# Dense filler products, value products and weight foldings moved on TensorE, and the last expert finished in two halves

## The diff under test

- `turn` takes a bank as filler, and then issues one dense product of 256 columns between each two transposes. The first turns (both batches), batch 0 of the second, and the second half of the third turn use it.
- More dense products ahead of these turns: 4 to 5, 1 to 2, 8 to 11 and 1 to 2. Three new ones stand between the second and the third group of scores.
- `v1(0)`, the first value product of batch 0, moves from between two down products to behind the last down product, and `v1(1)` follows it.
- The foldings 2 and 3 move from ahead of the last turn to the two sides of the wait for `h_ready`. Dense products stand beside the foldings that stay, and the 20 dense products around `h_ready` become 12. Copies of foldings 2 and 3 move on ScalarE to behind the tanh of `h`. Banks are renamed for it.
- The last expert's addition, the statistics and the power go in two halves of two tiles instead of one group of four.

```diff
@@ -326,8 +326,8 @@
...
-        V_BANK, ZZ_BANK, R_BANK, U_BANK, BASE_BANK, DOT_BANK, HV_BANK = (7, 7, 1, 2), (3, 4), (5, 6), 0, 7, 3, ((2, 4), (1, 1))
-        WH_BANK = (4, 5, 1, 2)
+        V_BANK, ZZ_BANK, R_BANK, U_BANK, BASE_BANK, DOT_BANK, HV_BANK = (7, 2, 1, 2), (3, 4), (5, 6), 0, 7, 3, ((2, 4), (1, 1))
+        WH_BANK = (4, 5, 0, 1)
...
@@ -448,13 +448,16 @@
...
                 rstd_half(h)
-            rstds(2)
+            rstd(2, 0)
+            for n in range(2):
+                tiles = slice(T_OWN + 2 * n, T_OWN + 2 * n + 2)
+                rsqrt(rs[:, tiles], ve[:, tiles], var_ready, 6 + n, rstd_ready)
             mine = slice(T_OWN, T_OWN + TB)
             rsqrt(r1[:, mine], ve1[:, mine], y_arg, 1, rms_ready)
-            for n, tiles in ((7, slice(T_OWN, T_OWN + 1)), (8, slice(T_OWN + 1, T_OWN + TB))):
+            for n, tiles in ((8, slice(T_OWN, T_OWN + 1)), (9, slice(T_OWN + 1, T_OWN + TB))):
                 rsqrt(rs[:, tiles], ve[:, tiles], var_ready, n, rstd_ready)
-            rsqrt(rs[:, 0:1], ve[:, 0:1], var_ready, 9, rstd_ready)
+            rsqrt(rs[:, 0:1], ve[:, 0:1], var_ready, 10, rstd_ready)
             pool.wait_ge(zb_ready, 1)
...
@@ -663,13 +666,11 @@
...
             weigh(2 * NE - 2)
+            begin_em()
             v_out(0)
-            begin_em()
+            v_out(1)
             heads_in(0)
             heads_in(1)
-            v_out(1)
-            heads_in(2)
-            heads_in(3)
             def mix(l):
...
@@ -707,6 +708,8 @@
...
             act.activation(warm[:, :], ones[:, 0:1], ACT.Exp)
+            heads_in(2)
+            heads_in(3)
...
@@ -764,16 +767,18 @@
...
-            def stream(o, n):
+            def stream(o, n, width=SEQ):
                 for _ in range(n):
-                    mm(B(o), dense[:, 0:P], dense[:, :], start=True, stop=True)
+                    mm(B(o)[:, 0:width], dense[:, 0:P], dense[:, 0:width], start=True, stop=True)
...
-            def turn(k, tiles=range(NT)):
+            def turn(k, tiles=range(NT), filler=None):
                 for t in tiles:
+                    if filler is not None and t > tiles[0]:
+                        stream(filler, 1, 2 * P)
                     pe.wait_ge(z_ready, NT * k + t + 1)
...
@@ -813,20 +818,20 @@
...
-            stream(4, 4)
-            turn(0, range(TB))
+            stream(4, 5)
+            turn(0, range(TB), 4)
             context_keys()
-            stream(4, 1)
-            turn(0, range(TB, NT))
+            stream(4, 2)
+            turn(0, range(TB, NT), 4)
             outputs(0)
...
             value_rows(1)
-            stream(6, 8)
-            turn(1, range(TB))
-            stream(6, 1)
+            stream(6, 11)
+            turn(1, range(TB), 6)
+            stream(6, 2)
...
@@ -1010,13 +1015,14 @@
...
                     pe.wait_ge(rest_copied, 2)
-                if n == 1:
-                    pe.wait_ge(v_done, 1)
+                if n == 3:
+                    pe.wait_ge(v_done, 2)
                 mm(B(V_BANK[n]), w_mid[:, M_V + P * c:M_V + P * c + P], xT[:, SEQ * b:SEQ * b + SEQ], start=True, stop=True).then_inc(v_ready, 1)
...
             scores0(1)
+            stream(1, 3)
             scores0(2)
...
@@ -1084,8 +1090,9 @@
...
                     turn(2, range(TB))
-                if n == NE + 5:
-                    v1(0)
+            v1(0)
+            v1(1)
+
             def fold_heads(n):
...
@@ -1097,14 +1104,12 @@
...
             fold_heads(0)
+            stream(3, 2)
             fold_heads(1)
-            v1(1)
-            fold_heads(2)
-            fold_heads(3)
-            pe.wait_ge(v_done, 2)
-            turn(2, range(TB, NT))
-            pe.wait_ge(wh_copied, 4)
-            stream(4, 6)
+            stream(3, 3)
+            pe.wait_ge(v_done, 1)
+            turn(2, range(TB, NT), 3)
+            stream(3, 4)
...
@@ -1137,6 +1142,7 @@
...
             z1(0)
+            pe.wait_ge(wh_copied, 2)
             r1_(0)
...
@@ -1153,9 +1159,12 @@
...
             pe.wait_ge(base_done, 1)
-            stream(5, 8)
+            pe.wait_ge(u_sum, 1)
+            fold_heads(2)
+            stream(5, 2)
             pe.wait_ge(h_ready, 1)
-            stream(5, 12)
+            fold_heads(3)
+            stream(5, 10)
...
@@ -1169,6 +1178,7 @@
...
             turn_keys(B(3), (0,))
+            stream(5, 1)
             pe.wait_ge(xT_ready, 3)
...
@@ -1568,15 +1578,29 @@
...
                 dve.wait_ge(dn_used, n)
-                for i in range(TB):
-                    t = T_OWN + i
-                    ins = dve.scalar_tensor_tensor(X[:, t, :], B(DOWN_BANK[n % 2])[:, P * i:P * i + P], gate[:, t, n % NE:n % NE + 1],
-                                                   X[:, t, :], ALU.mult, ALU.add)
-                ins.then_inc(dn_used, 1)
-            dve.wait_ge(dn_used, 2 * NE)
-            variances(2, 1, 1.0 + EPS, EPS * EPS)
+                for k in range(2):
+                    tiles = (T_OWN + 2 * k, T_OWN + 2 * k + 1)
+                    for t in tiles:
+                        i = t - T_OWN
+                        ins = dve.scalar_tensor_tensor(X[:, t, :], B(DOWN_BANK[n % 2])[:, P * i:P * i + P], gate[:, t, n % NE:n % NE + 1],
+                                                       X[:, t, :], ALU.mult, ALU.add)
+                    if k == 1:
+                        ins.then_inc(dn_used, 1)
+                        dve.wait_ge(dn_used, 2 * NE)
+                    else:
+                        link(ins)
+                    for t in tiles:
+                        ins = dve.bn_stats(st[:, t, :], X[:, t, :])
+                    link(ins)
+                    for t in tiles:
+                        ins = dve.bn_aggr(mv[:, t, :], st[:, t, :])
+                    link(ins)
+                    dve.tensor_scalar(ve[:, tiles[0]:tiles[0] + 2], mv[:, tiles[0]:tiles[0] + 2, 1], 1.0 + EPS, EPS * EPS,
+                                      ALU.mult, ALU.add).then_inc(var_ready, 1)
             dve.tensor_scalar(ve1[:, :], mv[:, :, 1], EPS, None, ALU.add).then_inc(y_arg, 1)
-            normal(2, 1)
+            for t in range(T_OWN, T_OWN + TB):
+                dve.wait_ge(rstd_ready, 6 + (t - T_OWN) // 2)
+                dve.tensor_scalar(Z[:, t, :], X[:, t, :], mv[:, t, 0:1], rs[:, t:t + 1], ALU.subtract, ALU.mult).then_inc(z_ready, 1)
             dve.wait_ge(em_begun, 1)
...
@@ -1664,7 +1688,7 @@
...
                 t = T_OWN + i
-                dve.wait_ge(rstd_ready, 7 if i == 0 else 8)
+                dve.wait_ge(rstd_ready, 8 if i == 0 else 9)
                 dve.tensor_scalar(Z[:, t, :], X[:, t, :], mv[:, t, 0:1], rs[:, t:t + 1], ALU.subtract, ALU.mult).then_inc(z_ready, 1)
...
@@ -1713,7 +1737,7 @@
...
             link(dve.tensor_reduce(am[:, 0:1], Z[:, 0, :], AX.X, ALU.max, apply_absolute_value=True))
-            dve.wait_ge(rstd_ready, 9)
+            dve.wait_ge(rstd_ready, 10)
             link(dve.tensor_scalar(am[:, 0:1], am[:, 0:1], rs[:, 0:1], EPS, ALU.mult, ALU.max))
...
```

## What the kernel has to compute

```python
x = x + _L0_attn_ref(_layernorm(x), ...)           # decaying scan, RMS norm, output product
x = x + _L0_xattn_ref(_layernorm(x), ctx_1024, ...) # 16 heads of width 8
x = x + _L0_ffn_ref(_layernorm(x), ...)
x = x + _L1_attn_ref(_layernorm(x), ...)
x = x + _L1_xattn_ref(ctx_1024, _layernorm(x), ...) # 8 heads of width 64
x = x + _L1_ffn_ref(_layernorm(x), ...)

# _L0_ffn_ref
h = jnp.einsum('nh,ehd->end', xt, up_proj)
hidden = jax.nn.silu(h[..., :D]) * h[..., D:]
out_e = jnp.einsum('end,edh->enh', hidden, down_proj)
out = jnp.einsum('ne,enh->nh', gate, out_e)

# _L1_attn_ref
xn = (x - mean) * jax.lax.rsqrt(var + 1e-05) * ln_w + ln_b
v = jax.nn.silu(xn @ Wv.T + bv)
mx = _ema(xn, ema_delta, ema_alpha, ema_beta, ema_gamma, ema_omega)
base = mx @ Wmx.T + bmx
u = jax.nn.sigmoid(base[..., :D])
zr = jax.nn.silu(base[..., D:D + ZDIM + HDIM])
hx = base[..., D + ZDIM + HDIM:]
z, r = (zr[..., :ZDIM], zr[..., ZDIM:])
...
attn = _laplace(qk)
h = jnp.einsum('blm,bmh->blh', attn, vb)
h = jax.nn.silu(hx + h * r @ Wh.T + bh)
return residual + u * (h - residual)
```

## The kernel as it stood

| what | value |
|---|---|
| time, median of 3 runs | 181.43 us (181.22 to 184.87) |
| time of the profiled execution | 180.35 us |
| span of its slowest core (core 2) | 178.6 us, mean granted clock 0.940 |
| spans of cores 0 to 7 | 172.9, 178.2, 178.6, 172.3, 176.4, 173.3, 174.1, 173.6 us |
| mean granted clock of cores 0 to 7 | 0.978, 0.940, 0.940, 0.967, 0.949, 0.980, 0.980, 0.980 |
| busy share on core 2 | PE 92%, PEld 62%, DVE 71%, ACT 54%, POOL 16% |
| dense products (L770) on core 2 | 76 of them, 24.1 us busy |

### Profiler output for the unedited kernel

One profiled execution on the slowest core, in us unless ns is written; L12 is line 12 of the kernel. 1 busy time (PEld: TensorE's weight loads), 2 busy tenths in 40 slices (PEclk: granted clock), 3 DMA queues, 4 the chain that ended last, 5 costly groups with the idle time before them and its releaser, 6 DMA issues.

```text
span 178.6 us, 3431 instructions; the slowest of 8 cores (172.3 to 178.6 us)
## 1 busy us (share of the span) xinstructions
PE 163.5 (92%) x1271; PEld 111.5 (62%) x1271; DVE 126.0 (71%) x360; ACT 96.0 (54%) x215; POOL 28.6 (16%) x71
## 2 busy tenths in 40 slices
PE   7989997799999999999899999799996969999982
PEld 2338953354564555777677778445972648789971
DVE  0386672747788959897899996758897677774561
ACT  2178032446756356189965987747733545636021
POOL 3081268741000110011000100400003000000110
PEclk9995559879999999999999999969999999999998
DMA  4529992000000000000000000000000000000000
GB/s 92 172 94 288 321 341 95 2 0 0 4 4 2 4 4 0 0 0 6 0 0 0 0 6 0 0 0 4 2 0 0 0 0 4 0 0 0 4 0 15
DMA packets 1832, 6.52 MB, mean 37 GB/s; under 512 B 331, under 2 KB 664, under 8 KB 1432
## 3 DMA queue, kind: packets, MB, share of 16 engines
q1 hardware_dynamic: 1528, 6.15, 10.9%
q10 hardware_dynamic: 288, 0.16, 0.4%
HBM read 6.24 MB, written 0.07 MB: 35 GB/s over the span
## 4 chain that ended last, share of the span: by engine, by line
PE 67%; DVE 18%; ACT 4%; issue 4%; DMA 4%; POOL 2%; DVEq 0%; ACTq 0%
PE banks L989 12%; PE banks L1004 7%; PE banks L1206 5%; PE banks L1188 5%; PE banks L770 4%; PE banks L932 4%; PE banks L902 4%; DMA X<-in_x 4%; POOL rs L365 2%; PE banks L1195 2%; DVE mx L1361 2%; PE banks L863 2%; PE banks L804 2%; PE banks L778 2%; PE banks L838 2%
## 5 line engine op out<-in xcount | busy, mean ns | idle before, releaser
L365 POOL TENSOR_TENSOR rs<-ve,half 128x4 f32<-128x4 f32 (+3 forms) x13 | 11.8, 906 | 129.2 <-DVE ve L1266 43.6
L770 PE MATMUL banks<-dense 128*128 128x512 bf16 x76 | 24.1, 470 | 1.4 <-POOL dense L355 1.3
L989 PE MATMUL banks<-xhl,uphl 128*128 128x512 f16 x96 | 23.3, 379 | 0.0
L624 ACT ACTIVATE turned<-banks,gate 128x128 f32<-128x128 f32 x60 | 17.2, 382 | 2.7 <-PE banks L1004 1.7
L1004 PEld LDWEIGHTS banks<-w_dn,hid 128*128 128x128 f32 x128 | 16.6, 192 | 2.4 <-issue 0.6
L1361 DVE TENSOR_REDUCE mx<-banks 128x8 f32<-128x616 f32 x16 | 12.7, 798 | 7.0 <-PE banks L863 6.9
L1004 PE MATMUL banks<-w_dn,hid 128*128 128x128 f32 x128 | 16.7, 275 | 0.0
L770 PEld LDWEIGHTS banks<-dense 128*128 128x128 bf16 x76 | 8.5, 119 | 13.0 <-issue 7.6
L544 ACT ACTIVATE turned<-banks 103x1024 f32<-103x1024 f32 (+1 forms) x16 | 12.2, 810 | 7.1 <-PE banks L915 7.1
L989 PEld LDWEIGHTS banks<-xhl,uphl 128*128 128x128 f16 x96 | 9.4, 100 | 8.1 <-issue 0.4
L1474 DVE SCALAR_TENSOR_TENSOR hid<-banks,queries 128x512 f32<-128x512 f32 x16 | 11.0, 685 | 1.1 <-ACT queries L613 1.1
(11 more groups left out here) (263 smaller groups left out, 320.5 us busy)
## 6 DMA issues: line engine op xcount, KB each, us to landing
bias<-in_rows SPq DMA_DIRECT2D x1, 1152.0 KB, 12.0
w_up<-in_up SPq DMA_DIRECT2D x1, 1024.0 KB, 9.2
w_heads<-in_heads SPq DMA_DIRECT2D x1, 1024.0 KB, 16.9
w_mid<-in_mid SPq DMA_DIRECT2D x1, 676.0 KB, 6.0
X<-in_x SPq DMA_DIRECT2D x2, 256.0 KB, 6.7
w_dn<-in_down SPq DMA_DIRECT2D x1, 512.0 KB, 11.1
w_ffn<-in_ffn SPq DMA_DIRECT2D x1, 512.0 KB, 13.8
early<-in_early SPq DMA_DIRECT2D x1, 487.0 KB, 7.9
```

The lines of the kernel that those rows point to most:

```text
L365: pool.tensor_tensor(o, i, half[0:o.shape[0], 0:o.shape[1]], ALU.pow).then_inc(done, 1)
L624: ins = act.activation(weighted[:, n % 2, P * i:P * i + P], B(DOWN_BANK[n % 2])[:, P * i:P * i + P], ACT.Copy, scale=gate[:, t, e:e + 1])
L770: mm(B(o), dense[:, 0:P], dense[:, :], start=True, stop=True)
L989: ins = mm(o, uphl[:, w, e, FE * s:FE * s + FE], xhl[:, x, SEQ * b:SEQ * b + SEQ], start=(p == 0), stop=(p == 2))
```

## On the chip

The kernel now needs 5.0% less time.

The changed kernel takes 173.52 us (median of 5 executions, 172.63 to 182.17), the kernel before beside it 182.51 us (median of 5). The ratio is 0.950, with a 95% interval of 0.940 to 0.960, so the kernel is faster by about 5%. The forecast was 178.2 us with a range of 175.4 to 181.4 us. Single executions of one kernel scatter, because in some of them several cores have a lower mean clock, as in the one of 182.17 us (four cores at 0.92 to 0.93), which is not in the ratio.

The account below looks back on a forecast made before the run. The prediction took TensorE on the slowest core as the bound, busy 92% of the span but long at its lower clock. From 181.4 us it took 2.2 for the serial stretch and 1.0 for the weighed chance: 178.2 us, range 175.4 to 181.4.

Parts of the forecast that it names:

- The start: Dense products added at the first two turns and scores: counted as zero, plus a one-third chance of 3 us, weighed 1 us.
- the case that the clock holds from 13 us on: Fillers between the first tiles keep the clock from 13 us: 3 us more on cores 1, 2 and 4; chance one third.
- The fast one: Case in which fillers between the first tiles keep the clock from 13 us: 3 us gained besides the 2.2; chance one third.
- the row that the prediction went by: Profile row of core 2 before: 13 to 20 us at clock 0.55, read as a stretch the fillers might lift.
- The cost: Added fillers at the start: 1.2 us if the clock is back by then, 2.3 us if not.
- The serial stretch: From the last expert to the mixer's first product: 2.2 us less, all on the path.
- The value product behind the last down product: Moved from between two down products, where it took 1.02 us, it costs nothing there: 0.6 us gained.
- The halves: Last expert's four additions of 1.13 us go in halves, so half of GpSimd's power is done early: about 0.4 us.
- The faster turns: Within the stretch from the last expert to the mixer: 0.2 us gained.
- The dense products behind the turn: Ahead of the mixer's first product, four begun earlier instead of six end before the first activation does: 1.0 us gained.
- The foldings around the wait for `h`: Foldings replace dense products of equal length: zero.
- The strongest way to the other side: Clock still falls at 13 us, fillers run at half speed ahead of ready tiles, last turn gains only 1 us: 182.8 us.

## Afterwards

### Why the prediction was wrong

The kernel became faster because the clock of its TensorE stays at 2.4 GHz where that of the kernel before fell. In the two traces, from 8 us on, the slowest core before spent 20.5 us at half clock and took 178.6 us, and the slowest core after spent none and took 170.8 us. Of the 7.8 us between them, 0.7 us is an earlier input and 0.65 us the late serial stretch as it is shortened at full clock. What remains, some 6.4 us, is put down to the clock. For the 0.65 us a core of the kernel before that had full clock there is the measure: on core 5 before, the stretch from the last expert's up products to the mixer's first product took 12.86 us, after the change it takes 12.21 us.

The medians differ by more than the traces, 9.0 us (182.51 to 173.52). Dense products in two places take part in that. With those at the start put back as before and the rest changed, the kernel took 178.05 us, 6.8 below the 184.84 of the kernel before on the same chip. With those at the start as the only change it took 181.63 us, 3.2 below. So by the medians the late part of the change gives the larger share, though the two traces show almost only the start.

- **The start was the step that failed.** The prediction counted the added dense products at the start as zero, 1.2 us of cost against 1.2 us of gain, and gave only one third to the case that the clock holds from 13 us on. That case was the one that came. Between the two traces the start gave 5.4 us, beside the 0.7 us of the input (4.0 us up to the end of the second turn's first half, 1.4 us from there to the transposes of the score maxima). With these dense products as the only change, the profiled execution took 175.23 us, 5.1 below the 180.35 of the kernel before (one execution each). With them alone put back, the profiled execution was only 1.9 us above the changed kernel's median, as its longest stretch at half clock was 6.8 us and not 13.7, and the median was 4.5 above. The forecast of 178.2 us was an average between two cases neither of which lies there. The fast one by its own terms, 181.4 - 2.2 - 3 = 176.2 us, was still 2.7 us too slow. One reason can be read off the trace: the row that the prediction went by ends at 20 us, and core 2 before stayed at half clock until about 28 us (0.50 from 20 to 27 us).
- **The cost was read from a row at half clock.** Eight dense products had taken 3.59 us and had kept a ready tile waiting. From this the prediction concluded that eleven would cost more. But in the changed kernel, where the clock holds, eleven take 2.53 us, end 0.3 us before the first tile, and cost nothing. Duration and clock are not independent: the filler's own price halves when it works.
- **What holds the start.** With the first turn put back as before, 4 and 1 dense products ahead of its halves in place of 5 and 2 and nothing between its tiles, five of eight cores fell to half clock between 11 and 22 us and the kernel took 175.49 us. With the counts kept and only the six short products between the tiles left out it took 173.53 us, as the full change. So the two more products ahead do nearly all of it: without the short ones two cores still fell for 3.4 us, and the time does not show it. With the second turn and the scores put back, the first turn's part held up to 22 us, and seven cores fell after that. The profiled execution took 174.89 us, the median of five 179.86.
- **The serial stretch was right in sign, and near in size partly by luck**, 2.2 us forecast and 1.8 us measured. The value product behind the last down product brought the last expert forward by 0.7 us, where 0.6 was expected. The halves brought nothing, where 0.4 us was expected: from the last expert's first addition to the end of the turn it was 5.28 us on core 5 before and is 5.34 us now. The first tile is ready at 107.87 us and is turned at 108.87, since a folding and three dense products stand ahead of it. The faster turns, taken at 0.2 us, are in these 5.34 us and gave nothing either. The dense products behind the turn gave the 1.0 us forecast, but only because the clock was low. On core 5 before, six of them at full clock already ended in time, 1.57 us from the turn to the product against 1.58 now. No run has the new order of the work alone, so these parts are read between traces.
- **The foldings around the wait for `h`** were counted as zero, and zero it was: from the mixer's first product to the last addition 57.0 us before and 57.1 after.
- **The strongest way to the other side** was that the clock still falls and the fillers run at half speed ahead of ready tiles, 182.8 us (its terms, 181.4 + 2.3 - 1.0, give 182.7). The trace of the changed kernel does not show it. With the start as before and the rest changed, the profiled execution took 175.45 us, 1.9 above the changed kernel's median, so the start's products pay even in an execution in which the fall is short.
- **What the prediction did not see at all** is a third level of the clock, 0.81. It had no term for the five dense products ahead of the third turn, and so none for the larger share of the median gain. Without these five and the three between the tiles every core fell to 0.81 at 117 us and did not come back, and the kernel took 182.36 us, 8.8 more than the changed one. With the five alone back it took 172.81 us, with the three alone back 182.07 us. None of the eight cores was at that level in the profile of the kernel before, so it explains nothing of the 7.8 us between the two traces. In other executions of the kernel before, many cores had a mean clock of 0.89 to 0.93 and spans of 180 to 184 us, as these runs have, but no trace was taken of them, so their cause is inferred.

The runs show that dense products, and not the order of the work, carry most of the gain: with the new order and the start's dense products kept and only these eight at the third turn left out (five ahead, three between the tiles) the kernel took 182.36 us, beside 184.89 for the kernel before. The five products make the late fall rare and do not rule it out. In 7 of 26 executions that kept them, one of the changed kernel's own among them (182.17 us), one to four cores had a mean clock below 0.95. Without them it was 15 of 15.

Why the level of 0.81 follows a thin stretch some 7 us later is open, and so is whether the thin stretch is the cause. It alone does not suffice: in the run with only the three short products kept, core 4 was busy 1.97 of 3 us from 107 to 110 us and kept 1.00, and core 0, busy 2.02 of 3 us in the same execution, sank. Core 5 of the kernel before was busy 1.89 of these 3 us and kept 1.00 to 132 us. The four dense products behind the turn are not the trigger, as without them the level came too (184.15 us).

The Trainium skill (page "TensorE: Matmul & The Clock Gate", section "What's actually happening") says that the low clock is the default and that activity releases it. The traces agree: the low stretches follow ones in which TensorE was partly idle, as on core 2 before, where TensorE stood idle from 114.4 to 115.5 us and 116 to 120 us ran at 0.57. The wait alone does not decide it: core 5 waited the same 1.11 us ahead of its turn at 109.65 us and kept 1.00 until 132 us.

### What to carry to other kernels

When a profile shows stretches at half clock, read a filler's duration at both levels before counting it as a cost: the filler that is late at 1.2 GHz may end early at 2.4. State two cases with their own times rather than their average. Fill each wait for itself, ahead of the tile rather than between tiles, and try leaving every filler out once, since two products decided 2 us and five decided 9 us here, while nine others decided nothing that the time shows. Look at several executions of each variant, as one trace shows one of them.

### What the runs showed of the hardware

- Beside 1.00 and 0.50 there is a level of 0.81. Without the five products ahead of the third turn it came at 117 us, some 7 us after TensorE had been thinly busy around 107 to 110 us (1.81 of 3 us on core 1), and the clock did not come back to 1.00. A core at this level needed 177.8 us where a core of the other die in the same execution needed 170.2 us.
- The Trainium skill (page "TensorE: Matmul & The Clock Gate", section "Seeing it yourself") describes a peak-current limit that takes a whole die to 13/16 of the clock within about 5 to 20 us once three of its cores run dense products, and that operands of all ones do not trip. The 0.81 in the traces agrees with 13/16. The rest agrees in part. The filler products here are of all ones, but the products on data are not: in the run with the five products left out and the three kept, TensorE of every core was busy 62 of the 64 us from 40 to 104 us at 1.00, and the level came only at 117 us. In five of its six executions four cores of one die were low together, but in the other one only two were (178.3 and 177.8 us at 0.929, beside 170.0 and 168.8 us at 0.997). With none at the turn at all, cores 2 to 5 were low together in three of five executions, two of each die.
- The column of the granted clock reads 1.00 in the first microseconds of the traces, while the weights of the dense products are loaded every 0.43 us, the same pace as on core 2 of the kernel before from 24 to 27 us at 0.50. At 1.00 eleven such products took 2.53 us, 0.23 us each.
- The stretches at half clock were 3.4, 6.8, 10.2 or 13.7 us long, added up from the windows of 1 us. Which cores have them, and how long, differs from execution to execution of one kernel.
